# Six sign jobs in the first stage, another product order in the output stage, eight store buffers

### Which function is being tuned?

```python
# x: [4, 4096, 2048] f32; 16 query heads, 4 key/value heads, 128 wide
xn = layernorm(x)
q, k, v = xn @ Wq.T + bq, xn @ Wk.T + bk, xn @ Wv.T + bv      # k, v repeated over 4 groups
sq, sk = elu(q) + 1, elu(k) + 1
kv, k_sum = sum_s(sk * v), sum_s(sk)                          # over the whole sequence
attn = (sq @ kv) / (sq @ k_sum + 1e-6)
s = attn @ Wo.T
h = relu((xn @ sign(up).T) * up_scale)                        # up: [8192, 2048]
g = silu((h @ sign(down).T) * down_scale * output_scale)
y = x + s * g
```

### What was edited?

Six of the 32 jobs now run in the first stage, in two sets of buffers, and the other 26 run beside pairs 9 to 34. The output stage has the order p1, p2, p3, p6, p5, p7, p4 in place of p1, p2, p6, p7, p5, p4, p3, with other sums on VectorE; its stores have eight buffers in place of four. Three of the first four attention blocks are loaded a pair earlier or inside the last pair, the blocks of Wo in the order 0, 1, 3, 2 on earlier signals. In the attention pairs `attn_mult(old, 6)` goes ahead of `sq(g, 0)`. In the very last group of the fourth stage the first two banks share three of their four loads before the fourth is asked for. The diff, cut to its core:

```diff
-J0 = 6
+NKV = 6
+J0 = 9
...
+PROD2 = [["p1", "p2", "p3", "p6", "p5", "p7", "p4"],
+         ["p1", "p2", "p6", "p7", "p5", "p4", "p3"]]
 HBLK = dict(p2=0, p4=1, p5=2, p6=3, p7=4, p3=5, p1=6)
 WBLK = dict(p1=0, p2=1, p3=2, p7=3, p5=4, p6=5, p4=6)
 WOPOS = dict(p1=0, p2=1, p3=3, p6=4, p7=2, p5=5, p4=1)
-EMIT = dict(p2=0, p5=1, p4=2, p3=3)
-SUMS = dict(p6=0, p7=1, p5=2)
+EMIT = [dict(p2=0, p5=1, p7=2, p4=3), dict(p2=0, p5=1, p4=2, p3=3)]
+LOWER = [("p7", "p4"), ("p5", "p4")]
+RIGHT = [("p5", "p7"), ("p5", "p3")]
+SUMS = [dict(p3=0, p6=1, p5=2, p7=3), dict(p6=0, p7=1, p5=2)]
 KT = [1, 4]
+LAST = [(b, kt) for b in range(2) for kt in range(3)] + [(0, 3), (1, 3)] + [
+    (b, kt) for b in range(2, 8) for kt in range(4)]
 NHO = 14
 NHD = 56
...
-        def jf(name):
-            return part(r1, 50 + JFPOS[name], KB, FP8)
+        def job_raw(k, half):
+            slab, kb0 = (r0, 64 + 8 * (k % 2)) if k < NKV else (r1, 42)
+            return part(slab, kb0 + 4 * half, 4 * KB, BF16)
+
+        def job_sign(k, kb0, n):
+            slab, base = (r0, 96 + 8 * (k % 2)) if k < NKV else (r1, 50)
+            return part(slab, base + kb0, n * KB, FP8)
+
...
-        s_st = [part(r1, 85 + i, KB, BF16) for i in range(4)]
+        s_st = [part(r1, 81 + i, KB, BF16) for i in range(8)]
         wo_b = [part(r0, 16 * i, 16 * KB, BF16) for i in range(6)]
-        wd = [part(r0, k, 8 * KB, FP8) for k in (0, 8, 16, 24, 32, 40, 64, 72)]
+        wd = [part(r0, k, 8 * KB, FP8) for k in (0, 8, 64, 72, 32, 40, 16, 24)]
...
                     if stage == 1 and k == 13:
-                        for b in range(8):
-                            bank_free(stage, pi, tq, b)
-                            for kt in range(n_kt):
-                                if b == 0:
-                                    e.wait_ge(h_in[(h0 + kt) % 4], 16 * ((h0 + kt) // 4 + 1))
-                                w = second_operand(stage, pi, tq, kt)
-                                mm = bank_product(b, h0 + kt, w, kt == 0, kt == n_kt - 1)
-                            mm.then_inc(mm2_s, 1)
+                        for b, kt in LAST:
+                            if kt == 0:
+                                bank_free(stage, pi, tq, b)
+                            if b == 0:
+                                e.wait_ge(h_in[(h0 + kt) % 4], 16 * ((h0 + kt) // 4 + 1))
+                            w = second_operand(stage, pi, tq, kt)
+                            mm = bank_product(b, h0 + kt, w, kt == 0, kt == n_kt - 1)
+                            if kt == n_kt - 1:
+                                mm.then_inc(mm2_s, 1)
                         continue
...
                     e.wait_ge(xs_s, k)
+                if k == 2:
+                    e.wait_ge(jsg_s, 2 * NKV)
+                elif k == 3:
+                    for i in range(2):
+                        e.wait_ge(j_out[i], 16 * (NKV // 2))
...
                     w_sums(g + 1)
+                if old is not None:
+                    attn_mult(old, 6)
                 if g < NQ:
                     sq(g, 0)
-                if old is not None:
-                    attn_mult(old, 6)
                 u3(g)
                 if old is not None:
                     attn_mult(old, 7)
...
+            def emit_s(p, pos, bank, acc):
+                n = EMIT[0][p] * 16 + pos
+                k = n % 8
+                if n >= 8:
+                    e.wait_ge(s_out[k], 16 * (n // 8))
+                e.tensor_tensor(s_st[k], bank, acc, ALU.add).then_inc(se_s, 1)
+
...
+            for pi, p in enumerate(PROD2[0]):
+                for pos in range(16):
+                    if p == "p1":
+                        continue
+                    tq, b = pos // 8, pos % 8
+                    bank = BK[b]
+                    e.wait_ge(mm2_s, 8 * group(0, pi, tq) + b + 1)
+                    if p == "p2":
+                        e.wait_ge(eva_s, pos + 1)
+                        if pos == 0:
+                            e.wait_ge(rel_s, 4 * NU)
+                            e.wait_ge(a11_out[0], 16 * (NPAIR // 2))
+                            e.wait_ge(a11_out[1], 16 * (NPAIR // 2))
+                        emit_s(p, pos, bank, acc1[pos])
+                    elif p == "p3":
+                        if pos == 0:
+                            e.wait_ge(j_out[0], 16 * (NJ // 2))
+                            e.wait_ge(j_out[1], 16 * (NJ // 2))
+                        e.tensor_tensor(acc3[pos], bank, acc1[pos], ALU.add).then_inc(evd_s, 1)
+                    elif p == "p6":
+                        e.wait_ge(evd_s, sums_before(0, "p3", 0) + pos + 1)
+                        e.tensor_tensor(acc3[pos], bank, acc3[pos], ALU.add)
+                        e.tensor_tensor(acc1[pos], bank, acc1[pos], ALU.add).then_inc(evd_s, 1)
+                    elif p == "p5":
+                        e.wait_ge(evd_s, sums_before(0, "p6", 0) + pos + 1)
+                        emit_s(p, pos, bank, acc3[pos])
+                        e.wait_ge(se_s, EMIT[0]["p5"] * 16 + pos + 1)
+                        e.tensor_tensor(acc3[pos], bank, acc1[pos], ALU.add).then_inc(evd_s, 1)
+                    elif p == "p7":
+                        e.wait_ge(evd_s, sums_before(0, "p5", 0) + pos + 1)
+                        emit_s(p, pos, bank, acc3[pos])
+                        e.tensor_tensor(acc1[pos], bank, acc1[pos], ALU.add).then_inc(evd_s, 1)
+                    else:
+                        e.wait_ge(evd_s, sums_before(0, "p7", 0) + pos + 1)
+                        emit_s(p, pos, bank, acc1[pos])
+                    if b >= 4:
+                        if p == "p2" and tq == 1:
+                            wo_sum(b - 4)
+                        elif p == "p3":
+                            wo_sum(4 * tq + b)
+                        elif p == "p6" and tq == 0:
+                            wo_sum(8 + b)
...
+            def sign_job(k, half):
+                if half == 0:
+                    e.wait_ge(j_in[k % 2], 32 * (k // 2 + 1))
+                    if k >= NKV:
+                        e.wait_ge(j_out[(k - 1) % 2], 16 * ((k - 1) // 2 + 1))
+                    elif k >= 2:
+                        e.wait_ge(j_out[k % 2], 16 * (k // 2))
+                e.activation(job_sign(k, 2 * half, 2), job_raw(k, half), AF.Sign,
+                             saturate=False).then_inc(jsg_s, 1)
...
+                if 2 <= st < 2 + 2 * NKV:
+                    sign_job((st - 2) // 2, st % 2)
...
             def load_job(k):
-                if k == 0:
+                if k < NKV:
+                    e.wait_ge(xn_s, 3 + 2 * k)
+                    if k >= 2:
+                        e.wait_ge(jsg_s, 2 * (k - 1))
+                elif k == NKV:
                     e.wait_ge(vps_s, NSUB)
                 else:
                     e.wait_ge(jsg_s, 2 * k)
                 for half in range(2):
                     cols = slice(half * 2048, (half + 1) * 2048)
-                    e.dma_start(jraw[:, cols], dn_pre[k, :, cols]).then_inc(j_in, 16)
+                    e.dma_start(job_raw(k, half), dn_pre[k, :, cols]).then_inc(j_in[k % 2], 16)
...
+            for k in range(NKV):
+                load_job(k)
+                if k >= 1:
+                    for i in range(4):
+                        job_sum(k - 1, i)
+            for i in range(4):
+                job_sum(NKV - 1, i)
...
-            for i, blk in enumerate((0, 1, 2, 3)):
-                if i == 0:
-                    e.wait_ge(p_s["p1"], NPAIR)
-                elif i == 1:
-                    e.wait_ge(p_s["p3"], NPAIR)
-                else:
-                    e.wait_ge(mm2_s, 8 * (i - 1))
+            for blk in (0, 1, 3, 2):
+                if blk == 2:
+                    e.wait_ge(mm2_s, 8)
+                else:
+                    e.wait_ge(p_s[{0: "p1", 1: "p2", 3: "p3"}[blk]], NPAIR)
                 for k in range(4):
                     cols = slice(k * 2048, (k + 1) * 2048)
-                    e.dma_start(wo_b[blk][:, cols], wo_pre[i, :, cols]).then_inc(wo_in[i], 16)
+                    e.dma_start(wo_b[blk][:, cols], wo_pre[blk, :, cols]).then_inc(wo_in[blk], 16)
...
+                if 9 <= st < 9 + 2 * NKV and st % 2:
+                    job_store((st - 9) // 2)
...
             for g in range(NPAIR):
-                if J0 + 2 <= g <= J0 + NJ + 1:
-                    job_store(g - 2 - J0)
+                if job_of(g - 2) is not None:
+                    job_store(job_of(g - 2))
                 if g >= 1:
                     blocks_store(g - 1)
+                    if g == NPAIR - 1:
+                        h_load(1)
                     sums_store(g - 1)
-                if g == NPAIR - 1:
+                a11_store(g)
+                if g == NPAIR - 2:
                     h_load(0)
-                a11_store(g)
-                if g == NPAIR - 1:
-                    h_load(1)
+                    h_load(2)
             blocks_store(NPAIR - 1)
```

(201 more changed lines are left out.)

### What did one profiled run look like?

One profiled execution on the slowest core, in us unless ns is written; L12 is line 12 of the kernel. 1 busy time (PEld: TensorE's weight loads), 2 busy tenths in 40 slices (PEclk: granted clock), 3 DMA queues, 4 the chain that ended last, 5 costly groups with the idle time before them and its releaser, 6 DMA issues.

```text
span 2342.6 us, 29685 instructions; the slowest of 8 cores (2330.1 to 2342.6 us)
## 1 busy us (share of the span) xinstructions
PE 2250.6 (96%) x10880; PEld 1033.0 (44%) x10880; DVE 1114.4 (48%) x1363; ACT 711.4 (30%) x691; POOL 502.1 (21%) x495
## 2 busy tenths in 40 slices
PE   4999999998999999999999878999999999999998
PEld 2555544443344444444444333444444444444443
DVE  3779867766555555555555316520033011244443
ACT  2333345564455555555555310000010000011010
POOL 0000000003344443534444200000023000034333
PEclk7999999999999999999999999999999999999999
DMA  8444414457898888888888793383347232457553
GB/s 207 126 130 136 96 32 100 102 121 148 194 205 203 203 194 219 186 206 200 194 213 200 170 206 106 133 271 112 131 170 222 91 147 86 159 168 254 174 191 101
DMA packets 173326, 381.04 MB, mean 163 GB/s; under 512 B 11776, under 2 KB 120320, under 8 KB 156416
## 3 DMA queue, kind: packets, MB, share of 16 engines
q1 hardware_dynamic: 130720, 247.49, 30.9%
q0 software_dynamic: 32528, 114.31, 28.5%
q10 hardware_dynamic: 9936, 17.35, 2.1%
HBM read 339.26 MB, written 127.93 MB: 199 GB/s over the span
## 4 chain that ended last, share of the span: by engine, by line
PE 86%; DMA 7%; DVE 3%; issue 2%; ACT 1%; POOL 1%; DVEq 0%; POOLq 0%; SPq 0%; ACTq 0%
PE psB L417 15%; PE psC L417 11%; PE psA L472 10%; PE psB L472 10%; PE psA L417 10%; PE psC L472 10%; PE psM L472 5%; PE psN L472 5%; PE ps_k L331 5%; PE ps_v L341 5%; DMA r<-aS 2%; DMA hS<-r 2%; DMA r<-wv_cm 1%; PE ps_tr L300 1%; DMA sS<-r 1%
## 5 line engine op out<-in xcount | busy, mean ns | idle before, releaser
L417 PE MATMUL psB<-r 128*128 128x512 bf16 x1920 | 442.9, 382 | 7.2 <-DVE r L640 4.8
L417 PE MATMUL psC<-r 128*128 128x512 bf16 x1280 | 291.9, 379 | 2.4 <-DVE r L648 2.4
L417 PEld LDWEIGHTS psB<-r 128*128 128x128 bf16 x1920 | 188.7, 98 | 237.4 <-issue 15.8
L417 PE MATMUL psA<-r 128*128 128x512 bf16 x1280 | 291.9, 379 | 0.0
L472 PE MATMUL psA<-r 128*128 128x512 fp8e4 (+1 forms) x1120 | 260.3, 387 | 29.2 <-DMA r<-aS 19.4
L472 PE MATMUL psB<-r 128*128 128x512 fp8e4 (+1 forms) x1120 | 252.7, 379 | 0.0
L472 PE MATMUL psC<-r 128*128 128x512 fp8e4 (+1 forms) x1120 | 252.7, 379 | 0.0
L999 ACT ACTIVATE r<-r,os_bc 128x512 f32<-128x512 f32 x64 | 46.1, 722 | 578.5 <-DVE r L787 578.5
L1113 POOL TENSOR_TENSOR r<-r 128x512 f32<-128x512 f32 x64 | 81.3, 1271 | 584.7 <-DVE r L764 580.6
L417 PEld LDWEIGHTS psC<-r 128*128 128x128 bf16 x1280 | 124.9, 98 | 152.2 <-issue 3.3
L417 PEld LDWEIGHTS psA<-r 128*128 128x128 bf16 x1280 | 125.0, 98 | 149.7
(11 more groups left out here) (117 smaller groups left out, 2372.4 us busy)
## 6 DMA issues: line engine op xcount, KB each, us to landing
r<-hS SPq DMA_DIRECT2D x56, 1024.0 KB, 4.8
r<-dn_pre POOLq DMA_DIRECT2D x64, 512.0 KB, 8.0
r<-up_pre POOLq DMA_DIRECT2D x64, 512.0 KB, 8.5
hS<-r SPq DMA_DIRECT2D x32, 1024.0 KB, 11.4
wS<-r SPq DMA_DIRECT2D x32, 896.0 KB, 9.1
r<-wS SPq DMA_DIRECT2D x28, 1024.0 KB, 7.1
r<-x_own SPq DMA_DIRECT2D x16, 1024.0 KB, 6.0
r<-x_oth SPq DMA_DIRECT2D x16, 1024.0 KB, 5.5
```

The costliest lines, as they stand in the source:

```text
L417: mm = e.matmul(CHAIN[p][:, j * 512:(j + 1) * 512], w[:, c * 128:(c + 1) * 128], x[:, c * 1024 + j * 512:c * 1024 + (j + 1) * 512], start= ...
```

### How long did it take before?

| What | Value |
|---|---|
| Time, median of 3 (range) | 2346.38 us (2344.58 to 2347.37) |
| Time of the profiled execution | 2344.15 us |
| Its span, slowest core (all cores) | 2342.6 us (2330.1 to 2342.6) |
| TensorE matmul / VectorE / ScalarE / GpSimd busy | 96% / 48% / 30% / 21% |
| Sixteen matmuls of the output stage, undisturbed | 3.62 us |
| One sign of half a job on ScalarE (64 of them) | 1901 ns |
| Store of one job, issue to landing (median) | 9.1 us |
| A quarter of a block of Wo, issue to landing, 1290 to 1445 us (median) | 20.1 us |

### What did the forecast say?

TensorE, busy for 96% of the span, was taken to set the time, so the change is worth what it does to TensorE's gaps. 23 + 5 + 8 - 3 = 33 us gained gave 2313 us, from 2297 to 2331.

### What happened to the run time?

Change in run time: +0.64%.

The changed kernel took 2361.42 us (median of 4) against 2345.48 us on the same chip: ratio 1.0064, 95% interval 1.0044 to 1.0084. It is slower by about 15 us where 33 us less were forecast.

A forecast was written before the change was run, and what follows sets the result against it.

The forecast's parts named there:

- the signs fit: First stage: ScalarE has 93.50 us of work in 254, so 23 us of signs fit; differences and store waits cost perhaps 3 us.
- way to the other side: Slowed VectorE and store-held ScalarE lose 4 us in each of twelve subtiles, output stage wins only 30: 2365 us; slower 0.05.
- two rows of TensorE's waits: Attention pairs: 9.8 us waiting for VectorE's multiplication; around the first of up: 4.8 us lost; 8 us counted as won.
- 23 of the 31.3 us: Output stage: three gaps of 25.5 us together and 5.8 us of slow matmuls behind them; 23 us counted as won.
- as forecast (5): Last group of the fourth stage: fourth load wanted 5 us later, so 3.71 us and about 1.8 us of slow matmuls go.

### Why was the prediction wrong?

**The main cause.** The change made the kernel slower, 2361.42 us against 2345.48, because in the first stage ScalarE waits for the stores of the very jobs that moved there. A sign may write its buffer only when the store of the job before last has landed. That store stands in SyncE's queue behind a load that waits for ScalarE's latest normalisation, which comes just ahead of the sign in ScalarE's own program. So the store always starts when the wait begins, and ScalarE stands for as long as a transfer takes to land: 57.7 us in four waits. TensorE had 37.9 us of gaps from it, and ran slowly after each gap (sixteen matmuls took 5.49 to 6.42 us instead of 3.62, another 8.7 us in all): the first stage grew from 301.5 to 349.7 us. With these stores issued two subtiles earlier and nothing else altered, the first stage took 302.2 us and the kernel 2314.26 us.

**The step that failed: "the signs fit", with 3 us for GpSimd's differences and the waits for stores.** For the six jobs that enter the first stage the prediction compared sums of busy time with the length of the stage: 93.50 us of ScalarE's work and 23 us of signs in 254 us. That says that ScalarE has room, and it has; it doesn't say when ScalarE may go on. The order of the commands had to be followed through three engines (normalisation, load, store, sign), and it closes a loop with a transfer's landing time in it. The profile before had the price: a job's store took 9.1 us to land, longer than a subtile's 8.1 us (in the changed kernel the first took 16.0). The term was 48 us, not 3.

**The warning named the size but not the shape.** The prediction's way to the other side was 2365 us, with ScalarE held by a store and VectorE slowed by GpSimd's differences, in twelve subtiles of 4 us each. The time came out about 4 us from it, and twelve times 4 us is the 48 us that the first stage lost. That is luck: there were four waits, of about 9.5 us on TensorE, and only the store made them, since with the differences kept and the stores earlier the loss is gone. Of the 30 us that it granted the output stage, 9.6 were won there; all three later stages together won 37.

**The pairs won 22.7 us, not 8.** The prediction counted the idle time of two rows of TensorE's waits, 9.8 and 4.8 us. In the attention pairs 1 to 6, where of the whole change only VectorE's earlier multiplication could help, 6.6 us were won, near to what the rows said; no run has this edit alone. The four pairs around the first of `up` (7 to 10) were worth 17.2 us, and with the jobs put back there they lost 12.9 us again. The idle time before the matmuls of one line was too small a measure; the lengths of the pairs (124.4 us for pairs 7 to 10 against 24.2 us each later) showed the whole of it.

**The output stage won 9.6 us, not 23.** The prediction expected 23 of the 31.3 us that three gaps and the slow matmuls behind them cost, and had no term for a new gap. The three old gaps did go. But the second half of p1's sums lies where the last pair's blocks wait for their store, and ScalarE's copy waited 29.1 us for it. Before, the same copy had waited 18.6 us for the same store, hidden behind TensorE's 11.84 us wait for an attention block. The copy could go on 42.5 us after the last pair's end before, and 43.6 us after it now: the store came no earlier, so taking the block's wait away bared the next. The trace shows why it was late: VectorE could make the last sums that it carries only when the store of the pair before had landed (a wait of 13.7 us), and beside the loads of Wo that store took 33.4 us and the last one 25.4, where the one before them, ahead of these loads, had taken 4.4. That the loads of Wo are the cause is not shown by a run of its own. With the sums laid elsewhere the gap of 16.7 us vanished and one of 8.4 us behind a load came up, so the stage went to 201.6 us and the kernel to 2350.1. VectorE's wait for the last block of Wo, which the prediction expected inside p2, didn't come.

**The fourth stage won 4.8 us, as forecast (5).** The gap and the slow matmuls of its last group are gone from the trace; no run has this edit alone.

The rest of the miss is in the sum: -22.7, -9.6 and -4.8 us against +48.2 us give +11 us, as the median core's span shows (2345.8 against 2335.1); the slowest core, which sets the time, lost 14.3 us. Without the loop the three other stages would have left some 37 us; with the stores issued earlier the kernel took 2314.26 us, 31 us less than the kernel before and 1 us from the forecast of 2313. Even that nearness is in part luck: the gains forecast, 23 + 5 + 8 = 36 us, are near to the 37 us measured only because the pairs won 15 us more than said and the output stage 13 us less.

### What carries over to other kernels?

Room on an engine, as busy time against the stage's length, is not leave to go on. Before work is put into the idle time of an in-order engine, follow each of its waits back to the command that ends it, and see whether that command stands, in another queue, behind something that the waiting engine itself must do first; if so, the engine stands for the landing time of the transfer every time. Issuing the transfer earlier in that queue removes the wait once the lead is as long as the landing: here two subtiles, about 16 us, against 15 us to land. And when a gap is taken away, look for waits of other engines that end inside it: they are the next gap.

### What did the runs show of the hardware?

With GpSimd's differences beside it, VectorE took longer at two kinds of operation only. These are VectorE's lines in the first stage (36 to 290 us), before (line, operation, shapes, count, busy us, mean ns, idle before):

```profile
L581 DVE TENSOR_SCALAR r<-r 128x512 f32<-128x512 f32 x30 | 12.8, 427 | 3.2
...
L525 DVE SCALAR_TENSOR_TENSOR negmr<-mv,rstd 128x1 f32<-128x1 f32 x30 | 4.6, 153 | 1.0 <-ACT rstd L847 0.8
```

and with the jobs in the stage and their stores earlier:

```profile
L613 DVE TENSOR_TENSOR r<-ps_v,r 128x512 bf16<-128x512 f32 x30 | 20.6, 685 | 0.6 <-PE ps_v L356 0.4
...
L602 DVE TENSOR_SCALAR r<-r 128x512 f32<-128x512 f32 x30 | 15.7, 522 | 3.2
L541 DVE SCALAR_TENSOR_TENSOR negmr<-mv,rstd 128x1 f32<-128x1 f32 x30 | 15.5, 516 | 2.2 <-ACT rstd L891 2.2
```

An operation on one column takes 516 ns on the mean instead of 153, while the eviction from PSUM beside it keeps its 685 ns (691 before). The mean hides two cases: the six operations of L541 that run beside a difference take 1963 ns (up to 1967), the other 24 take 155. GpSimd's shortest differences take 2000 ns. VectorE's busy time rises from 205.70 to 216.98 us, and TensorE doesn't feel it: this first stage took 302.2 us against 301.5 before. The Trainium skill, "SBUF — State Buffer", section "SBUF: two separate sides", says that VectorE and GpSimd share a port pair by an exclusive lock, which VectorE needs for operations with two SBUF inputs (against an operation of GpSimd that reads SBUF, as the differences do) or in a two-port mode, and that the one who comes second waits for the whole instruction of the other. This trace agrees: L541 and L602, the two lines that grew, read SBUF alone, L541 with two inputs (in which mode L602 runs the trace doesn't tell); each slow L541 starts during a difference and ends within 0.02 us of its end. Who comes first decides: the sum of two SBUF tensors at L610 starts each time just as a difference ends and keeps its 686 ns, and the difference behind it takes 2341 to 2347 ns instead of 2000.
